# One edge group in nine, instead of eleven, gathered by one-hot products

## The edit

One group in 9 is picked (41 groups instead of 33), from group 16 on. The 49 blocks of a picked group are spread over nine steps instead of ten, the last of them the group's own step. In the step behind a picked group TensorE makes the blocks after the step's counts, product and transposes. ScalarE evacuates a picked product ahead of the copies of that step. The source numbers have two int16 buffers and a copy in PSUM that is written at a step of its own. 15 of 49 matches are direct. The table is split in 7 steps instead of 14, and 20 row fetches instead of 15 go by the Sync queue. GpSimd's fetches become (391 - 41) x 4 - 20 = 1380.

```diff
-GAP = 11
+GAP = 9
...
-    SPLIT_STEPS = 2 * LTURNS
+    SPLIT_STEPS = LTURNS
...
         return [(j * NT + a, j, a) for j, g in enumerate(PICKED) for a in range(NT)
-                if g - (GAP - 1) + a * (GAP - 1) // NT == step]
+                if g - (GAP - 1) + a * GAP // NT == step]
+
+    DIRECT_BLOCKS = range(DIRECT, NT - DIRECT, DIRECT)
...
-        return -(-order // DIRECT)
+        j, a = divmod(order, NT)
+        return j * len(DIRECT_BLOCKS) + sum(1 for b in DIRECT_BLOCKS if b < a)
...
-    ROW_CHUNKS = 8
-    ROW_BATCH = P // (2 * ROW_CHUNKS)
+    ROW_CHUNKS = 6
+    ROW_FIRST = [P * part // ROW_CHUNKS for part in range(ROW_CHUNKS + 1)]
...
-        src_16 = agg[:, 0, NT * C:NT * C + GE // 2].bitcast(I16)
+        src_16 = [t_buf[:, NPS, b * (GE // 2):(b + 1) * (GE // 2)].bitcast(I16) for b in range(2)]
...
-                for block_now in blocks_of(n):
-                    pick_rows(*block_now)
+                if n - 1 not in PICKED:
+                    for block_now in blocks_of(n):
+                        pick_rows(*block_now)
                 window_counts(n)
                 product(n)
                 if n not in PICKED:
                     turn_gathered(n)
+                if n - 1 in PICKED:
+                    for block_now in blocks_of(n):
+                        pick_rows(*block_now)
...
+            def spread_sources_16(j):
+
+                act.wait_ge(src_row_in, 16 * (j + 1))
+                wait(act, node_matched, copied_to((j - 1) * NT))
+                act.activation(src_16[j % 2].rearrange("p (k g) -> p k g", k=K), src_rows(), ACT.Copy).then_inc(src_16_ready, 1)
+
+            def spread_sources_bank(j):
+
+                act.wait_ge(src_row_in, 16 * (j + 1))
                 wait(act, node_direct, direct_to(j * NT))
...
+                act.activation(src_bank.rearrange("p (k g) -> p k g", k=K), src_rows(), ACT.Copy).then_inc(src_bank_ready, 1)
...
                     keep_eT(n + 1)
+                if n in PICKED:
+                    keep_z(n)
                 for block_next in blocks_of(n + 1):
                     copy_match(*block_next)
-                keep_z(n)
-                if n < SPLIT_STEPS and n % 2 == 1:
-                    split_high(n // 2)
+                if n not in PICKED:
+                    keep_z(n)
+                if n < SPLIT_STEPS:
+                    split_high(n)
                 for j, g in enumerate(PICKED):
+                    if n == g - GAP - 3:
+                        spread_sources_16(j)
                     if n == g - GAP - 1:
-                        spread_sources(j)
+                        spread_sources_bank(j)
...
                 if a == 0:
-                    dve.wait_ge(src_ready, 2 * (j + 1))
+                    dve.wait_ge(src_16_ready, j + 1)
+                if a == DIRECT_BLOCKS[0]:
+                    dve.wait_ge(src_bank_ready, j + 1)
...
-                if n < SPLIT_STEPS and n % 2 == 0:
-                    split_low(n // 2)
+                if n < SPLIT_STEPS:
+                    split_low(n)
```

More of the change, by code:

```diff
@@ L191, in gnn_kernel @@
         p_low = sb_over("p_low", agg_base, [P, NT, C], F32R)
-        src_16 = agg[:, 0, NT * C:NT * C + GE // 2].bitcast(I16)
-        assert NT * C + GE // 2 <= TABLE
         node_id = sb("node_id", [P, NT])
@@ L308, in gnn_kernel @@
         low_ready = sem("low_ready")
-        src_ready = sem("src_ready")
+        src_16_ready = sem("src_16_ready")
+        src_bank_ready = sem("src_bank_ready")
         node_direct = sem("node_direct")
@@ L478, in load_sources @@
                 n = PICKED[j]
-                wait(sp, src_ready, 2 * j)
+                wait(sp, src_bank_ready, j)
                 sp.dma_start(src_all, src[n * GE:(n + 1) * GE].partition_broadcast(P)).then_inc(src_row_in, 16)
@@ L487, in load_row_indices @@
                              allow_slow_non_contiguous=True).then_inc(row_idx_in[f % 2], 16)
+            row_nodes = {}
             def fetch_rows(c, half):
@@ L493, in fetch_rows @@
                     return
[L494 to L505, removed]
+                first, end = ROW_FIRST[part:part + 2]
+                middle = (first + end) // 2
+                if half == 0:
+                    if part == 0:
+                        sp.wait_ge(p_out, 16 * LTURNS)
+                        sp.wait_ge(row_idx_in[f % 2], 16 * (f // 2 + 1))
+                        if f >= 2:
+                            sp.wait_ge(g_turned, regular_to(BY_ROWS[f - 2]) + 1)
+                    _, row_nodes[c] = nc.values_load_multi_w_load_instructions(
+                        row_idx[0:1, f % 2, first:end], engines=(mybir.EngineType.SP,), min_val=0, max_val=N - 1,
+                        skip_runtime_bounds_check_because="node numbers are below N")
+                for p in range(first, middle) if half == 0 else range(middle, end):
+                    sp.dma_start(win_rows[p:p + 1, f % 2, :], p_dram[ds(row_nodes[c][p - first], 1), :]).then_inc(rows_in[f % 2], 16)
                 if part == ROW_CHUNKS - 1 and half == 1 and f + 2 < len(BY_ROWS):
@@ L837, in pick_rows @@
                     wait(pe, picked_saved, j)
-                if order % DIRECT == 0:
+                if a in DIRECT_BLOCKS:
                     pe.wait_ge(node_direct, direct_to(order) + 1)
@@ L1024, in keep_z, with src_rows @@
                 act.activation(z_buf[:, n % EB, 0:edges], bank[:, 0:edges], ACT.Identity, bias=vecs[:, 5:6]).then_inc(saved, 1)
-            def spread_sources(j):
+            def src_rows():
+                return src_all.rearrange("p (g k) -> p k g", k=K)
+            def spread_sources_16(j):
                 act.wait_ge(src_row_in, 16 * (j + 1))
-                wait(act, node_matched, copied_to(j * NT))
+                wait(act, node_matched, copied_to((j - 1) * NT))
+                act.activation(src_16[j % 2].rearrange("p (k g) -> p k g", k=K), src_rows(), ACT.Copy).then_inc(src_16_ready, 1)
+            def spread_sources_bank(j):
+                act.wait_ge(src_row_in, 16 * (j + 1))
                 wait(act, node_direct, direct_to(j * NT))
-                rows = src_all.rearrange("p (g k) -> p k g", k=K)
-                act.activation(src_16.rearrange("p (k g) -> p k g", k=K), rows, ACT.Copy).then_inc(src_ready, 1)
-                act.activation(src_bank.rearrange("p (k g) -> p k g", k=K), rows, ACT.Copy).then_inc(src_ready, 1)
+                act.activation(src_bank.rearrange("p (k g) -> p k g", k=K), src_rows(), ACT.Copy).then_inc(src_bank_ready, 1)
             def copy_match(order, j, a):
-                if order % DIRECT == 0:
+                if a in DIRECT_BLOCKS:
                     return
@@ L1207, in match_nodes @@
                 if a == 0:
-                    dve.wait_ge(src_ready, 2 * (j + 1))
+                    dve.wait_ge(src_16_ready, j + 1)
+                if a == DIRECT_BLOCKS[0]:
+                    dve.wait_ge(src_bank_ready, j + 1)
                 if order == 0:
                     dve.wait_ge(abs_out, 16)
-                if order % DIRECT == 0:
+                    dve.wait_ge(high_ready, LTURNS)
+                if a in DIRECT_BLOCKS:
                     wait(dve, node_hot_used, order - RING + 1)
@@ L1216, in match_nodes @@
                     wait(dve, node_copied, i - 1)
-                    dve.tensor_scalar(match_bf[:, i % 2, :], src_16, node_id[:, a:a + 1], None, ALU.is_equal).then_inc(node_matched, 1)
+                    dve.tensor_scalar(match_bf[:, i % 2, :], src_16[j % 2], node_id[:, a:a + 1], None, ALU.is_equal).then_inc(node_matched, 1)
             def split_low(i):
```

## The program it belongs to

```python
h = jnp.maximum(_layernorm(x), 0.0)
z = jnp.concatenate([h[src], edge_attr], axis=1) @ w1.T + b1      # (200000, 128)
e = jax.nn.elu(batchnorm(z, bn1_w, bn1_b))                        # statistics over all edges
agg = segment_sum(e, dst, 6250) / jnp.maximum(cnt, 1.0)[:, None]
y = jnp.concatenate([h, agg], axis=1) @ w2.T + b2
out = x + jax.nn.elu(batchnorm(y, bn2_w, bn2_b))
```

## Baseline

| what | value |
|---|---|
| busy in the span: PE, DVE, ACT, POOL | 2098.3, 1846.8, 1474.6, 1625.0 us |
| row fetches of GpSimd (L666) | 1417, busy 1354.4 us, idle before them 441.9 us, of that 428.6 "issue" |
| transposes of fetched rows (L831) from 220 to 1700 us | 1188, four per regular group; that is 297 regular groups or, with one group in 11 picked, 327 groups |
| granted TensorE clock in that stretch | 0.95 |
| last transposes of fetched rows | between 1820 and 1850 us |
| ScalarE, evacuation of a product (L1024) | 685 ns |
| ScalarE, copy of a match (L1044) | 625 ns |
| VectorE, match to bf16 (L1217) | 361 ns |
| VectorE, direct match (L1213) | 745 ns |
| VectorE, addition of the fetched part (L1203) | 678 ns |
| VectorE, statistics of a group (L1195) | 693 ns |

### Its profile

One profiled execution on the slowest core, in us unless ns is written; L12 is line 12 of the kernel. 1 busy time (PEld: TensorE's weight loads), 2 busy tenths in 40 slices (PEclk: granted clock), 3 DMA queues, 4 the chain that ended last, 5 costly groups with the idle time before them and its releaser, 6 DMA issues.

```text
span 2349.1 us, 53601 instructions
## 1 busy us (share of the span) xinstructions
PE 2098.3 (89%) x13765; PEld 1539.6 (66%) x13765; DVE 1846.8 (79%) x4165; ACT 1474.6 (63%) x2412; POOL 1625.0 (69%) x1673
## 2 busy tenths in 40 slices
PE   5689999989899989999899899899995799999996
PEld 5456666666666666666666666666663688888873
DVE  6577788778788778887778787778886688888886
ACT  5366666667676666776667666666662355555554
POOL 5777777777777777777777777777777455555543
PEclk9799999999999999999999999999997899999997
DMA  7555555555555555555555555555554777777741
GB/s 203 172 162 169 170 179 178 178 161 188 163 180 171 176 180 165 184 179 175 172 169 189 168 166 180 179 170 180 179 172 151 248 243 247 249 243 254 238 154 55
DMA packets 176504, 430.98 MB, mean 183 GB/s; under 512 B 36298, under 2 KB 64330, under 8 KB 176279
## 3 DMA queue, kind: packets, MB, share of 16 engines
q1 hardware_dynamic: 130648, 335.39, 41.8%
q0 software_dynamic: 45344, 92.86, 14.9%
q10 hardware_dynamic: 288, 0.26, 0.0%
HBM read 318.71 MB, written 109.66 MB: 182 GB/s over the span
## 4 chain that ended last, share of the span: by engine, by line
PE 45%; POOL 35%; issue 13%; ACT 2%; DVE 2%; DMA 1%; DVEq 0%; POOLq 0%; ACTq 0%; SPq 0%
POOL edge_buf L666 34%; PE ps L845 8%; PE ps L882 8%; PE ps L846 8%; PE ps L893 7%; PE ps L816 6%; PE ps L831 3%; PE ps L805 2%; PE ps L903 2%; POOL edge_buf L699 2%; DMA edge_buf<-p_table,src_idx 1%; PE ps L854 1%; ACT ps L1033 1%; PE ps L957 1%; DVE match_bf L1217 1%
## 5 line engine op out<-in xcount | busy, mean ns | idle before, releaser
L666 POOL DMA_INDIRECT edge_buf<-p_table,src_idx x1417 | 1354.4, 956 | 441.9 <-issue 428.6
L1024 ACT ACTIVATE edge_buf<-ps,vecs 128x512 f32<-128x512 f32 x391 | 267.9, 685 | 421.9 <-PE ps L816 414.9
L1217 DVE TENSOR_SCALAR match_bf<-agg,node_id 128x512 bf16<-128x512 int16 x1078 | 368.9, 361 | 127.7 <-ACT ps L1033 67.7
L816 PE MATMUL ps<-edge_buf,wT 128*128 128x512 f32 x716 | 409.6, 655 | 0.0
L845 PE MATMUL ps<-node_hot_a,p_high 128*128 128x512 f32 x693 | 304.3, 439 | 106.0 <-ACT edge_buf L1024 106.0
L699 POOL TENSOR_SCALAR edge_buf<-edge_buf,bn_k 128x1024 f32<-128x1024 f32 x196 | 234.2, 1195 | 214.6 <-PE ps L882 200.4
L831 PEld LDWEIGHTS ps<-ident,edge_buf 128*128 128x128 f32 x1417 | 178.7, 144 | 277.7 <-issue 164.9
L1073 ACT ACTIVATE edge_buf<-ps,minus_one 128x1024 f32<-128x1024 f32 x196 | 218.0, 1112 | 199.5 <-PE ps L882 199.5
L1015 ACT ACTIVATE edge_buf<-ps 128x512 f32<-128x512 f32 x391 | 232.7, 595 | 128.4 <-PE ps L805 124.9
L1203 DVE TENSOR_TENSOR edge_buf<-edge_buf,ps 128x512 f32<-128x512 f32 x358 | 242.6, 678 | 70.4 <-PE ps L831 47.0
L1044 ACT ACTIVATE node_hot_a<-match_bf 128x512 fp32r<-128x512 bf16 x462 | 274.0, 625 | 29.9 <-DVE match_bf L1217 25.4
(11 more groups left out here) (124 smaller groups left out, 3331.5 us busy)
## 6 DMA issues: line engine op xcount, KB each, us to landing
edge_buf<-in_edge_attr SPq DMA_DIRECT2D x130, 768.0 KB
z_edges<-edge_buf SPq DMA_DIRECT2D x130, 768.0 KB
edge_buf<-z_edges SPq DMA_DIRECT2D x130, 768.0 KB, 4.2
win_rows<-p_table SPq DMA_DIRECT2D x1920, 0.5 KB
edge_buf<-p_table,src_idx POOLq DMA_INDIRECT x1417
w_all<-in_src SPq DMA_DIRECT2D x33, 256.0 KB
p_table<-x_sb SPq DMA_DIRECT2D x7, 448.0 KB, 2.8
agg<-inverse_counts SPq DMA_DIRECT2D x31, 101.0 KB, 4.9
```

Of the source, the lines that this page charges most:

```text
L666: pool.indirect_dma_start(out=g_buf[0:rows, r % U, k * C:(k + 1) * C], out_offset=None, in_=p_dram[:, :], in_offset=bass.IndirectOffsetOnA ...
L816: pe.matmul(z_bank[:, 0:edges], wT[:, 1, :], t_buf[:, n % NPS, 0:edges], start=True, stop=True).then_inc(q_ready, 1)
L1024: act.activation(z_buf[:, n % EB, 0:edges], bank[:, 0:edges], ACT.Identity, bias=vecs[:, 5:6]).then_inc(saved, 1)
L1217: dve.tensor_scalar(match_bf[:, i % 2, :], src_16, node_id[:, a:a + 1], None, ALU.is_equal).then_inc(node_matched, 1)
```

## On the chip

Slower: a run takes 8.1% more time than it did.

The kernel with the change takes 2543.32 us (2540.25 to 2545.06), the kernel before 2353.68 us in the same comparison: 1.0805 times as long (95% interval 1.0789 to 1.0822), some 190 us slower.

What follows compares the result with a forecast made beforehand. TensorE, stalled behind each picked group, was to bound the edge stage: 40 + 3.9 + 2.4 = 46.4 us per period, 232 us more over 369 groups, less some 30 at the ends: 2550 us, 8 in 10 between 2465 and 2600.

Steps and rivals of the forecast that it cites:

- The removed fetches: GpSimd in the edge stage: 1417 - 1380 = 37 fetches fewer, 47 us, no gain unless TensorE's stall goes.
- The chain: Evacuation, copy, matches, direct match, addition, statistics behind the picked product: 4.5 us, less 0.60 of transposes, stalls TensorE 3.9 us.
- The clock: TensorE behind the stall at the counts: about 2.4 us lost to the lower clock in each of 41 periods.
- The period: TensorE's nine steps: 40 us of work, 3.9 of stall and 2.4 of clock loss, given as 46.4 us.
- the forecast's first term: TensorE's period of nine without stalls: 49 blocks, eight rests of a step and about 1.5 us, 40 us.
- The sum: Edge stage: 5.16 us per group against 4.53, 232 us over 369 groups, less some 30 us at the ends.
- The other side: Counts do not hold TensorE, GpSimd stays the limit and its 47 us show: 2306 us; chance of faster 0.09.

## Review

### Why the prediction was right

It forecast 2550 us (2465 to 2600) and slower; 2543.32 us was measured. The main cause is the one it named: behind a picked group (one gathered by one-hot products instead of row fetches) TensorE stands 4.2 us at the counts of the next step (135.3 us in 32 stalls between 200 and 1700 us), at the end of a chain through ScalarE and VectorE that begins with the picked product, and then works for a while at the lower clock. With the counts alone moved behind the blocks, the kernel took 2443.88 us, with the evacuation alone put back behind the copies 2443.25 us, and with 1.37 us of VectorE's work alone taken out of the chain 2480.69 us.

- *The removed fetches are not on the path.* The prediction let GpSimd's 37 fetches (47 us) count for nothing once TensorE's period is the longer. Right: GpSimd waits 196.8 us for TensorE between 200 and 1700 us, against 3.0 us before.
- *The chain.* Forecast 3.9 us of stall: a chain of 4.5 us less 0.60 us of edge transposes that fill it. Measured: 4.23 us in the mean of 32 stalls. In one of them the chain took 4.57 us, from ScalarE's evacuation at 1006.20 to the counts at 1010.77. It holds one link that was left out, the addition of the counts (0.20 us), and consecutive instructions overlap a little. The transposes ended at 1006.60 us and filled only 0.40 us of it. Each engine keeps its program's order, so an addition that needs nothing from the picked product waits with the match ahead of it: VectorE's third match came after 4.29 us of idle time. The Trainium skill (Perfetto Trace Analysis, Per-engine timelines) calls ScalarE, VectorE and GpSimd strict FIFO, and the trace agrees.
- *The clock.* Forecast 2.4 us lost per period, which was too much. Behind the stall one matmul of a block follows another by 0.42 us (1014.05 to 1014.47, granted clock 0.50), and later by 0.23 us (granted clock 1.00): the two levels, 1.2 and 2.4 GHz. Counts, product, transposes and six blocks took 6.72 us there; at the upper level they would take 1.49 us (1000.67 to 1002.16 in the same trace) and 6 x 0.47 us, together 4.3 us, so 2.4 us were lost. But behind the next stall the same work took 5.71 us, a loss of 1.4 us, and the two kinds come nearly in turn: the mean of 32 stalls is 6.24 us, so about 1.9 us were lost per period. The Trainium skill (TensorE: Matmul & The Clock Gate, Part 1) has the same two levels and the lower one after idle time, and the trace agrees.
- *The period.* Forecast 46.4 us (its terms, 40 + 3.9 + 2.4, add up to 46.3); measured 46.15 us in the mean, between 45.5 and 47.0. The stall was 0.3 us longer than forecast and the clock cost 0.5 us less, so that the sum came out this close is in part luck. What is left without both, 40.0 us, is the forecast's first term.
- *The sum.* Forecast 5.16 us per group against 4.53, and 30 us given back at the ends. Measured from 200 to 1700 us: 1044 transposes of fetched rows are 261 regular groups or 294 groups, 5.11 us each. Over 369 groups that is 214 us; the whole became 190 us longer, so the ends gave back about 24 us. The 30 us had been worked out from no row; that they were near is luck.
- *The other side.* The prediction said that without the stall at the counts GpSimd would stay the limit and 2306 us would be reached. That step failed. With the counts out of the way the kernel took 2443.88 us, because the Sync queue, which now makes 20 groups' row fetches, is full: it waits 4 us in 1500 (391 us for its stores alone before the change), and its edge loads come late. With the row fetches of before as well it took 2333.95 us, and then TensorE, busy 99% between 200 and 1700 us, is the limit, with GpSimd's fetches close behind. The prediction priced neither the queue's rows nor its register loads, which are slow in two cases of three; which of the two would be enough by itself is not shown, as both were put back together. The chain at the counts hid them: with the row fetches of before put back alone the kernel took 2538.48 us.

So the changed kernel has three limits, one behind the other, and only the highest shows: the chain at the counts (2543 us), the Sync queue (2444 us), TensorE's own work (2334 us). With the first two taken away, the change is worth 17 us against the kernel before.

### What to carry to other kernels

Before moving one call in an in-order engine, follow what stands behind it on every engine, down to the small operations: here a count of 0.3 us, put ahead of the blocks, tied TensorE to the end of VectorE's step, which hung on ScalarE's evacuation. When a stall is taken away, look at once which engine has stopped waiting: the next limit shows there, and it may be a queue that only issues transfers. A median can hide two kinds of the same instruction; list them in order before putting a price on one. Work moved to an idle queue has to fit in the period as it will be, not as it is.

### What the runs showed that I had not expected

What a load of registers cost on the Sync queue went with where it starts more than with how many numbers it fetches. In the kernel with the counts moved, 21 numbers took 1.6 us when they started at number 0 or 64 of their row (0.08 us each), and 4.5 us when they started at 21 or 85 (0.21 us each); the same six positions gave the same times in the changed kernel. In the kernel before, eight numbers took 0.70 to 0.72 us in the median when they started at 0, 16, 32 and so on, and 1.07 to 1.14 us at 8, 24, 40 and so on. That the alignment of the address is the reason fits all of these, but no run varied it alone. The Trainium skill has about 200 ns per register for the loads from HBM that the runtime adds, in bulk too (Runtime: NRT & Kernel Launch, Instruction fetch mechanics). Here the numbers lie in SBUF: the slow loads agree with that figure, the fast ones took less than half of it, and the measurement decides.

A one-row fetch takes some 0.40 to 0.52 us of the queue. An estimate from these: 21 of them (about 9 us) and their numbers (3.6 us in the mean) fill some 13 of the 14.6 us of its round; edges, stores and source numbers take most of the rest.

A TensorE full of work (1485 of 1500 us, no wait above 0.5 us) kept a granted clock of 1.00 in that stretch, with the counts behind the blocks and the row fetches of before. The kernel before, whose TensorE stood about 3.5 us in most periods, had 0.95.
